# Decoder block with a mixture of experts: two sets of recurrence buffers, another order of the work between stages, and the last layer norm begun beside the last two experts

**Trace summary.** One profiled execution on the slowest core, in us unless ns is written; L12 is line 12 of the kernel. 1 busy time (PEld: TensorE's weight loads), 2 busy tenths in 40 slices (PEclk: granted clock), 3 DMA queues, 4 the chain that ended last, 5 costly groups with the idle time before them and its releaser, 6 DMA issues.

```text
span 1844.9 us, 28642 instructions
## 1 busy us (share of the span) xinstructions
PE 1525.6 (83%) x11076; PEld 1163.4 (63%) x11076; DVE 780.8 (42%) x1829; ACT 466.0 (25%) x1133; POOL 293.1 (16%) x373
## 2 busy tenths in 40 slices
PE   3487888988988741179999999999999999999970
PEld 1255555555555520167878888888888888888860
DVE  5548889898896759931111111111111111111118
ACT  1544745746647330010101010101010101111100
POOL 2001111111111210011212121212121212121112
PEclk9697898987989765579999999999999999999995
DMA  5022132130321117017676767676767677777519
GB/s 148 1 69 69 46 115 69 47 115 14 101 46 47 46 46 307 0 45 283 219 288 222 284 219 285 221 284 225 278 228 276 227 276 234 269 237 267 182 23 356
DMA packets 91742, 309.71 MB, mean 168 GB/s; under 512 B 42326, under 2 KB 46428, under 8 KB 82332
## 3 DMA queue, kind: packets, MB, share of 16 engines
q1 hardware_dynamic: 78876, 287.87, 41.6%
q0 software_dynamic: 12800, 20.98, 7.0%
HBM read 272.52 MB, written 36.31 MB: 167 GB/s over the span
## 4 chain that ended last, share of the span: by engine, by line
PE 72%; DVE 14%; ACT 7%; issue 5%; DMA 1%; POOL 1%; SPq 0%; POOLq 0%; DVEq 0%; ACTq 0%
PE bank L854 34%; PE banks L866 14%; PE bank L568 6%; PE banks L869 4%; PE bank L704 3%; DVE arena L1165 2%; DVE arena L1532 2%; PE banks L658 2%; PE banks L642 1%; PE bank L570 1%; ACT arena L1000 1%; DVE arena L1665 1%; ACT arena L911 1%; DVE arena L1159 1%; ACT arena L926 1%
## 5 line engine op out<-in xcount | busy, mean ns | idle before, releaser
L854 PE MATMUL bank<-arena 128*128 128x160 f32 x4608 | 636.4, 300 | 0.7 <-issue 0.7
L854 PEld LDWEIGHTS bank<-arena 128*128 128x128 f32 x4608 | 628.7, 190 | 7.3 <-issue 7.3
L1648 DVE TENSOR_TENSOR arena<-arena,bank 128x160 f32<-128x160 f32 x256 | 82.2, 321 | 798.0 <-ACT arena L1124 798.0
L1124 ACT ACTIVATE arena<-bank 128x160 f32<-128x160 f32 x288 | 87.6, 304 | 855.6 <-PE bank L854 855.6
L866 PE MATMUL banks<-arena 128*128 128x512 f32 x576 | 255.6, 598 | 9.1 <-DVE arena L1650 9.1
L1827 POOL DMA_INDIRECT acc_rows<-arena,keep x64 | 102.3, 1599 | 777.1 <-DVE arena L1638 767.3
L866 PEld LDWEIGHTS banks<-arena 128*128 128x128 f32 x576 | 106.8, 190 | 139.0 <-issue 132.8
L568 PE MATMUL bank<-arena 128*128 128x512 f32 x256 | 133.3, 669 | 58.8 <-DVE arena L1165 58.8
L568 PEld LDWEIGHTS bank<-arena 128*128 128x128 f32 x256 | 53.2, 215 | 122.4 <-issue 87.0
L1165 DVE SCALAR_TENSOR_TENSOR arena<-arena 128x512 f32<-128x512 f32 x128 | 95.8, 748 | 3.4
L1000 ACT ACTIVATE arena<-bank,arena 128x128 f32<-128x128 f32 x256 | 72.9, 372 | 46.2 <-PE bank L543 46.2
(11 more groups left out here) (236 smaller groups left out, 1635.7 us busy)
## 6 DMA issues: line engine op xcount, KB each, us to landing
arena<-in_wup SPq DMA_DIRECT2D x32, 4096.0 KB, 12.5
arena<-in_wdn SPq DMA_DIRECT2D x32, 2048.0 KB
arena<-in_aup SPq DMA_DIRECT2D x32, 512.0 KB, 11.6
arena<-in_xT SPq DMA_DIRECT2D x8, 1024.0 KB, 5.3
arena<-in_kT SPq DMA_DIRECT2D x8, 1024.0 KB, 7.4
arena<-in_v SPq DMA_DIRECT2D x32, 256.0 KB, 7.6
x_rows<-arena SPq DMA_DIRECT2D x8, 1024.0 KB, 4.4
acc_rows<-arena SPq DMA_DIRECT2D x8, 1024.0 KB, 6.9
```

The costliest lines, as they stand in the source:

```text
L854: m = pe.matmul(u[:, g * CAP:(g + 1) * CAP], w, xeT[:, c, :], start=(c == 0), stop=(c == C - 1))
L1124: act.activation(sg[k], Ub[k][:, 0:CAP], ACT.Silu).then_inc(up_a(f"silu{j}"), 1)
L1648: dve.tensor_tensor(hact[:, j, :], sg[k], u, ALU.mult).then_inc(up_v(f"mul{j}"), 1)
```

**Old kernel.**

- time, median of 3 (lowest to highest): 1846.84 us (1846.5 to 1847.79)
- profiled execution: its time, its span: 1846.76 us, 1844.9 us
- busy: TensorE, VectorE, ScalarE, GpSimd: 1525.6, 780.8, 466.0, 293.1 us
- 420 to 495 us, in the middle of the pipeline: TensorE, VectorE, ScalarE busy; granted clock: 65.69, 65.43, 44.54 of 75 us; 0.88
- 1400 to 1740 us, among the experts: TensorE, VectorE busy; granted clock; share of the DMA engines: 337.39, 43.27 of 340 us; 1.00; 0.72
- 1798 to 1845 us, the end: TensorE, VectorE busy; share of the DMA engines; moved: 0, 37.20 of 47 us; 0.94; 355 GB/s

**Task.**

```python
# x, ctx: 8 batches x 512 tokens x 512 features, float32
x = layernorm(x + attn(x))            # s_t = a*s_{t-1} + (1-a)*x_t;  S @ W.T + b, plus a 5-tap depthwise convolution
x = layernorm(x + xattn(x, ctx, ctx)) # mLSTM cell: 8 heads, gates from q, k, v; exp-decay weighted scores, values, head norm
x = layernorm(x + ffn(x))             # router (256 hidden units) -> 32 experts, top 2;
                                      # each expert takes its 160 best tokens, silu(gate)*up, down, scatter-add of w*ye;
                                      # 16 small adapters, one to each pair of experts, added alike
```

**Change tried.**

`ST` and `cv` get two sets. ScalarE prepares the next batch's recurrence (`inputs`) at the head of the step rather than at its end, and VectorE's scans and taps go earlier among its other work; those of batch 1 go into step 0. On TensorE the scores of head pairs 2 and 3 go ahead of values 1 and 2, and the next batch's first decay product and first scores go ahead of the router's logits. At the end, the accumulator is loaded once expert 29's rows have landed; VectorE's statistics and ScalarE's scaling (which VectorE did before) go between the products of experts 30 and 31. The rows that these two experts add to (160 each) are gathered, normalised and scattered to the output once more, after the bulk stores. GpSimd issues these transfers, and the rows of the last expert leave in two parts, each as soon as it is ready.

```diff
--- before.py
+++ after.py
-        ST = room.take(C, T)
-        cv = room.take(C, T)
+        ST = [room.take(C, T) for _ in range(2)]
+        cv = [room.take(C, T) for _ in range(2)]
...
-        stT = room.take(T)
+        stT = gpart
...
+        fin = [room3.take(TB, D) for _ in range(NB)]
+        fx = [room3.take(2, D) for _ in range(2)]
...
-            sp.wait_ge(st_y, 32 * NE)
+            sp.wait_ge(st_y, 32 * (NE - 2))
             for b in range(NB):
                 src = acc_d[0:NTOK].rearrange("(n a p) d -> n p a d", a=TB, p=P)[b]
                 sp.dma_start(fin[b], src).then_inc(ld_f[b], 16)
             for b in range(NB):
-                sp.wait_ge(*fi_v.at("out", Batch(0, b)))
+                sp.wait_ge(*fi_a.at("out", Batch(0, b)))
                 sp.dma_start(out_d[b].rearrange("(a p) d -> p a d", p=P), fin[b]).then_inc(st_f, 16)
             sp.wait_ge(st_f, 16 * NB)
+            sp.wait_ge(st_r, 64)
...
@@ tensor step
                     broadcast_decay(n - 1, 1)
+                    scores(n - 1, 2)
                     values(n - 1, 1)
                     broadcast_max(n - 1, 6)
                 if a:
                     queries(n, (0, 1, 2, 3))
-                if s:
-                    scores(n - 1, 2)
                 if r:
                     router_in(n - 2, a, (0, 1))
                 if a:
...
                     gates_q(n, (2, 3))
                 if s:
                     broadcast_decay(n - 1, 2)
-                    values(n - 1, 2)
-                    broadcast_decay(n - 1, 3)
+                    scores(n - 1, 3)
                 if a:
                     gates_sum(n)
-                if s:
-                    scores(n - 1, 3)
                 if r:
                     router_hidden(n - 2, 0)
+                if s:
+                    broadcast_decay(n - 1, 3)
+                if r:
                     router_stats(n - 2, a)
                     router_hidden(n - 2, 1)
                     router_hidden_stats(n - 2)
+                if s:
+                    values(n - 1, 2)
                 if a:
                     gate_columns(n)
-                if s:
-                    values(n - 1, 3)
+                    broadcast_max(n, 0)
+                    scores(n, 0)
                 if r:
                     router_logits(n - 2)
-                if a:
-                    broadcast_max(n, 0)
-                    scores(n, 0)
+                if s:
+                    values(n - 1, 3)
+                if a:
                     broadcast_max(n, 1)
                     state(n)
...
@@ scalar inputs
-                act.activation(ST[:, c, :], xc[:, c, :], ACT.Identity, scale=a_one[:, c:c + 1])\
+                    act.wait_ge(*re_t.at(f"w{TB - 1}", b - 2))
+                act.activation(ST[b.slot][:, c, :], xc[:, c, :], ACT.Identity, scale=a_one[:, c:c + 1])\
                     .then_inc(re_a(f"u{c}"), 1)
...
@@ scalar step
                     decays(n - 1, 2)
+                if x1:
+                    inputs(n + 1, 0)
                 if a:
                     raw_rows(n, 0)
                 if s:
                     decays(n - 1, 3)
+                if x1:
+                    inputs(n + 1, 1)
                 if a:
                     raw_rows(n, 1)
+                if x1:
+                    inputs(n + 1, 2)
+                if a:
                     raw_rows(n, 2)
+                if x1:
+                    inputs(n + 1, 3)
                 if s:
                     decays(n - 1, 4)
                 if r:
...
                     raw_rows(n, 3)
                 if s:
                     decays(n - 1, 5)
-                if r:
+                if r and s:
                     squares(n - 2)
                 if a:
                     norm1_out(n)
+                    queries(n, (0, 1))
                 if s:
                     decays(n - 1, 6)
                 if a:
-                    queries(n)
+                    queries(n, (2, 3))
                 if r:
                     router_1(n - 2, a)
+                if r and not s:
+                    squares(n - 2)
                 if s:
                     decays(n - 1, 7)
-                if x1:
-                    inputs(n + 1, 0)
                 if a:
                     gates_0(n)
-                if x1:
-                    inputs(n + 1, 1)
-                if a:
                     gates_1(n)
                 if r:
                     router_stats(n - 2)
-                if x1:
-                    inputs(n + 1, 2)
                 if a:
                     gates_3(n)
                     gates_4(n)
...
                     router_2(n - 2, 0)
                     router_2(n - 2, 1)
                 if a:
+                    gates_5(n)
                     gates_f(n)
-                    gates_5(n)
+                    decays(n, 0)
                     gates_g(n)
-                if x1:
-                    inputs(n + 1, 3)
                 if r:
                     router_3(n - 2)
                 if a:
-                    decays(n, 0)
                     decays(n, 1)
                     first_state(n)
...
@@ scalar expert
+                    if last and j:
+                        normalised(2 * j + 6, 2)
                 if not last:
                     rows_in(e + 1)
+                if isinstance(e.t, int) and e.off == NE - 2:
+                    normalised(0, 8)
+                if last:
+                    normalised(2 * J + 8, NT - 2 * J - 8)
+
+            def normalised(first, count):
+
+                for i in range(first, first + count):
+                    n, tb = i // TB, i % TB
+                    if tb == 0:
+                        act.wait_ge(*fi_p.at("shift", Batch(0, n)))
+                    m = act.activation(fin[n][:, tb, :], fin[n][:, tb, :], ACT.Identity, scale=ln_rs[n][:, tb:tb + 1],
+                                       bias=ln_nb[n][:, tb:tb + 1])
+                    if tb == TB - 1:
+                        m.then_inc(fi_a("out"), 1)
...
@@ vector step
+                first = n.off == 0
                 if a:
                     norm1_stats(n, 0)
+                if first:
+                    retained(n + 1, 0)
                 if s:
                     scale_queries(n - 1, 0)
                 if a:
                     norm1_stats(n, 1)
+                if first:
+                    retained(n + 1, 1)
                 if r:
                     norm3_stats(n - 2)
                 if a:
                     norm1_stats(n, 2)
+                if first:
+                    retained(n + 1, 2)
                 if n.off >= 3:
                     softmax_2(n - 3)
                     top_two(n - 3)
                 if s:
                     weigh(n - 1, 1)
+                if a:
+                    norm1_stats(n, 3)
+                    norm1(n)
+                if first:
+                    retained(n + 1, 3)
+                if s:
                     head_out(n - 1, 0)
+                    scale_queries(n - 1, 1)
                 if r:
                     router_sparse(n - 2, 0)
-                if a:
-                    norm1_stats(n, 3)
-                    norm1(n)
-                if s:
-                    scale_queries(n - 1, 1)
-                if r:
                     router_sparse(n - 2, 1)
                     router_extreme(n - 2, 0)
                     router_extreme(n - 2, 1)
                     router_stats(n - 2)
+                x1 = x1 and not first
+                if x1:
+                    state_scan(n + 1, 0)
                 if s:
                     weigh(n - 1, 2)
                     head_out(n - 1, 1)
+                if x1:
+                    taps(n + 1, 0)
+                if s:
                     scale_queries(n - 1, 2)
+                    weigh(n - 1, 3)
                 if x1:
-                    retained(n + 1, 0)
-                if s:
-                    head_out(n - 1, 2)
-                    scale_queries(n - 1, 3)
-                    weigh(n - 1, 3)
+                    retained(n + 1, 1)
                 if a:
                     gates_2(n)
                     gates_3(n)
+                if s:
+                    scale_queries(n - 1, 3)
+                if a:
                     gates_4(n)
                 if x1:
-                    retained(n + 1, 1)
+                    state_scan(n + 1, 2)
+                if s:
+                    head_out(n - 1, 2)
+                if x1:
+                    taps(n + 1, 2)
                 if a:
                     gates_f(n)
                     weigh_values(n)
                     gates_g(n)
                 if x1:
-                    retained(n + 1, 2)
+                    retained(n + 1, 3)
+                if a:
+                    later_states(n)
                 if s:
                     head_out(n - 1, 3)
-                if x1:
-                    retained(n + 1, 3)
                 if r:
```

(183 more changed lines are left out.)

58 lines of the change are left out of this document (19 added, 39 removed).

**Effect.** Change in run time: -4.1%.

The changed kernel took 1770.74 us (median of 4, 1767.54 to 1773.05) beside 1846.91 us before: a ratio of 0.9586, 95% interval 0.9569 to 0.9602. It is 76.2 us faster where 53 were forecast, and lies 4 us under the range. The profiled execution took 1767.54 us (span 1765.7), the fastest of the four, so the trace shows some 3 us more gain than the median.

A forecast was written before the change was run, and what follows sets the result against it. No engine was held full in the pipeline; TensorE's largest wait was for the last tap, with VectorE's spare time limiting the gain. 1846.8 - 21 (pipeline) - 34 (end) + 2 (statistics) = about 1794 us, range 1775 to 1815.

The forecast's parts named there:

- the end: Behind the last expert's rows: only 320 rows remain, so the end lies near 1811 us instead of 1845, 34 us less.
- the 16 us of the prediction: After the last scatter lands near 1795 us: gather, about 4 us of statistics, root and scaling, then two scatters; about 16 us.
- the 2 us allowed for statistics between the last products: In the last experts: statistics placed between the last products may cost 2 us, added to the forecast time.
- 3 us for each of seven steps, 21 us, and nothing for the start: Pipeline: TensorE's wait for the last tap, about 4.5 us a step, nearly vanishes; 21 us gained after other waits return.
- that part of the gain would return as other waits: Pipeline: VectorE's work stays the same, so part of the gain returns as a wait for scores or head norms.
- The prediction's way to a slower time: Pipeline: TensorE's and VectorE's new orders block each other, 5 us a step over eight steps; 1852 us, chance of slower 0.03.
- The prediction's bound by VectorE: Pipeline: VectorE's work stays the same and has only some 10 us a step to spare, limiting the gain.

**Why the prediction was right about the end and wrong about the pipeline.**

The time fell from 1846.9 to 1770.7 us, by 76 where 53 were forecast. The direction was right; the time lies outside the range, and one term of the sum is the main reason: of the 23 us between forecast and time, the pipeline has 19 and the end 4. The 76 us come from two places: 36 from the new end, and 40 from the pipeline, where two sets of buffers and orders that match each other gain only together.

The end was sized well. The prediction counted the end behind the last expert's rows down from 55.4 us to 21.5, as only the rows that the last two experts add to are left to gather, norm and scatter: 34 us less. Measured, it is 19.0 us, 36.4 less in the trace. With the new end alone on the old pipeline the kernel took 1811.2 us, 36.1 less than before. The other 2.5 us are spread over the steps of this end. The last rows landed 4.4 us after they were ready, where 5.5 were counted; the gather took 4.0 and not 5; statistics, root and scaling up to the next issue took 4.5 and not 4; the last scatter took 6.1 us from its first issue to the end. For the scatters the 16 us of the prediction have room for two issues of 1.55 us and one landing of 3.7, 6.8 us, although it names two pairs one behind the other, which are four issues. That sufficed because expert 30's rows leave at 1753.65 us, while the last expert's gather is still under way. Of the 2 us allowed for statistics between the last products, 1.4 at most came: from the first product up to the last rows ready it took 983.5 us before, 984.9 after, and 983.3 with the new end alone.

The step that failed is "3 us for each of seven steps, 21 us, and nothing for the start". Measured in the traces: 5.0 us for each of seven steps, 4.2 ahead of the first, 4.3 behind the seventh, 43.9 together. Set against the kernel with the new end alone, the medians give 40.4 us. The prediction looked at one wait, that of TensorE for the last tap of the recurrence at a step's start (4.5 us a step), took the two sets of buffers as its cure, and held that part of the gain would return as other waits. For the two sets alone this mechanism is right, and the 21 us were too many: with two sets and the earlier taps, but the old order of everything else, the kernel took 1800.0 us, 11.2 less than with the new end alone; the wait for taps nearly vanished, and the waits for queries and gate columns grew from 22.4 to 36.0 us. What it gave no price was the new order of scores, values, heads, queries and gates, which it took for a risk alone. By themselves the new orders are a loss: with one set, and the recurrence where it stood before, the kernel took 1822.9 us, 11.7 more than with the old pipeline. Together the two give 40.4, where their effects one by one (11.2 gained, 11.7 lost) cancel. So the pipeline's whole gain, some 41 us (40.4 - 11.2 + 11.7), exists only when both are there; that is the main cause of the miss, and the reason why summing the waits one by one could not find it. The new start, which neither of these two runs has, is at most 5 us of it. Why they need each other shows in the waits. With one set, TensorE waited 41.6 us in six steps for the last tap; with two sets and the old orders, 1.5 us for taps, but 36 us for queries and gate columns; with both, no kind of wait of TensorE exceeds 8.5 us in total over six steps. Which of the many moves in the orders of ScalarE and VectorE count is not shown.

The order on one engine is no separate part either. With two sets and all orders new but TensorE's, the kernel took 1823.6 us: TensorE's values waited 35.6 us for VectorE to empty their bank. The prediction's way to a slower time, in which the two orders block each other, thus has a real counterpart, but only where one of them is left old, and by another wait than it named: VectorE's head output holds up the values, and not ScalarE's decays the scores. The change moves both orders together. The Trainium skill, "PSUM — Partial Sum Buffer", section "Engine vs sequencer instructions", says that the queues of ScalarE, VectorE and GpSimd are strictly first in, first out, and that matmuls start and complete in program order. The 35.6 us agree: nothing stepped past the work that waited.

The second set itself is needed. With one set, prepared by ScalarE at the first moment at which it is free, the kernel took 1796.5 us, 25.7 more than with two; the eight preparations in one block held up ScalarE's decays, for which TensorE waited 35.3 us, where it is 3.6 with two sets.

The prediction's bound by VectorE was looser than it said. VectorE's busy time in the five steps of batches 2 to 6 is nearly the same, 320.0 us before and 318.5 after, and those steps fell from 369.0 us to 345.4. VectorE's spare time fell from 9.8 us a step to 5.4: it gave 4.4 of its ten, not 3, and the steps ahead of these five and behind them gave their own part.

Part of each step's gain is TensorE's clock, which the prediction left out. The retention's 256 products were busy for 133.3 us before and 121.9 after, 11.4 less for the same work. Before, the first eight followed a wait of 2.2 to 5.6 us in every later step, and took 5.2 to 6.7 us; after, without a wait ahead of them, 3.6 to 3.7. Two such starts in the kernel before, and two in the kernel after, the second of them behind a wait of 1.9 us (length; busy us of PE, PEld, DVE, ACT, POOL; granted clock; DMA share; GB/s):

```profile
383.15:388.60 5.45, 5.45 (x10) 2.43 (x11) 5.31 (x11) 1.34 (x5) 0.00 (x0) 0.67 0.74 259
...
457.64:463.40 5.76, 5.76 (x10) 2.57 (x11) 5.59 (x12) 1.34 (x5) 0.00 (x0) 0.64 0.72 270
```

```profile
354.58:358.20 3.62, 3.62 (x10) 1.70 (x9) 3.38 (x11) 0.45 (x2) 0.00 (x0) 0.97 1.02 417
...
283.27:287.00 3.73, 3.73 (x10) 1.82 (x11) 3.46 (x12) 0.06 (x1) 0.00 (x0) 1.00 0.60 180
```

The granted clock of 0.64 to 0.67 is a stretch partly at the lower of the two levels (1.2 GHz) and partly at the full one (2.4 GHz). The Trainium skill, "TensorE: Matmul & The Clock Gate", section "Part 1: The HAM clock gate", says that the throttled state is the default and activity lifts it; these rows agree, since the slow starts are those behind a wait.

The clock is not what makes the 40 us. The same 256 products took 119.8 us with two sets and the old orders, in a kernel of 1800.0 us, and 118.0 with all new but TensorE's order, in one of 1823.6: they were as fast there as in the change. Over the whole pipeline the waits weigh more than the clock. The kernel that differs from the change by the old start alone can be set beside the kernel before, as both traces hold 3256 matmul records up to the search (that of the change lacks 38): the search starts at 658.4 us and not 698.1, TensorE's busy time ahead of it is 523.9 us and not 530.0, and its idle time 134.5 and not 168.1. So 34 of these 40 us are idle time of TensorE and 6 are products that ran faster. What the clock is worth by itself stays open, as no run changes it alone.

The start is undecided: with the old start alone put back, the kernel took 1769.8 us, the same as with the new one within the differences between executions, though its trace reaches the search 4.2 us later.

**What to carry to other kernels.**

In a pipeline where each engine runs its program in order, the largest wait is only the first limit: taking it away alone gave 11 us here, reordering alone lost 12, and both gave 40, so a price for one wait is a poor price for a change that also moves what stands behind it. Orders of engines that hand a buffer to and fro belong together: with TensorE's alone put back, 53 us were lost. A last pass over all the data can start before the last additions, if the few rows that these touch are done once more: 8 MB of load, norm and store went beside the last two of 32 experts for at most 1.4 us of delay.

**What the runs showed of the hardware.**

A wait of TensorE cost more than its length: behind waits of 2.2 to 5.6 us the next eight products took 5.2 to 6.7 us instead of 3.6. Shorter waits did so in some steps only: in the kernel after, the eight took 5.7 us behind a wait of 1.3 us, and behind waits of 1.9 us 3.7 us in two steps and 5.4 in a third, where the granted clock was 0.68. With two sets and all new but TensorE's order, they took 3.7 us behind waits of 0.7 to 1.7 us in all six steps that had one.

The cost is not only at a step's start: up to the search, the same 3256 products were busy for 523.9 us at a mean granted clock of 0.88 in the kernel with the old start put back, and for 544.9 us at 0.84 in that with TensorE's old order, whose waits are longer.

In the last two experts, whose last weight load was issued at 1684.8 us, TensorE was busy for 36.05 of the 37 us from 1708 to 1745 us, at a granted clock of 1.00, while the DMA engines were 98% busy with 355 GB/s of loads and stores.
